# Graph attention on one core: q and k projected in the odd step, 13 of 32 score masks written into banks, the last step's end in halves

## The chip, the cores and the metric

The kernel runs on one core of a Trainium2 chip. The time is the device time of one execution in microseconds, the median of three runs.

## The reference

Eight graphs of N = 1024 nodes, embeddings of E = 128, H = 4 heads of DK = 32. `adj` is int32, one in 64 entries is 1.

```python
Q = einsum('bnd,hde->bhne', x, Wq); K, V likewise with Wk, Wv
scores = einsum('bhne,bhme->bhnm', Q, K) / sqrt(32)
scores = where(adj[:, None] > 0, scores, -inf)
attn = softmax(scores, axis=-1)
heads = einsum('bhnm,bhme->bhne', attn, V)
concat = heads.transpose(0, 2, 1, 3).reshape(B, N, E)
y = x + concat @ Wo.T + bo
out = (y - mean(y)) / sqrt(var(y) + 1e-5)
```

## The kernel before

The work is cut into 16 steps: a step is half a graph, 512 query nodes (`HALF`). An even step and the odd one behind it are one graph. In a step, 32 tiles (`TILES`) are computed, tile t being 128 key nodes (group g = t // 4) for head t % 4: scores with keys on partitions and 512 queries along the row, so that softmax's sum runs over partitions.

- **q, k, v** of a graph come from `x_t`, the transposed embeddings, by PE (L418, L425). ACT copies q and k from PSUM (`copy`, L489, into `q_hi`, `k_hi`), DVE makes the rest (`low`, L566, `q_lo`, `k_lo`), and 24 DMAs per graph (`fill_stack`, L242) lay high and low parts under each other in `q_stack` and `k_stack`, 96 rows, so that one matmul gives the product to more digits. Row 97 holds the shift.
- **The shift.** For the exponent's sake the largest masked score of each query is found first: 16 `max` jobs per step, (block c of 128 queries, head h), each two matmuls of 512 columns (L412) into one of two PSUM buffers `job`, and one DVE operation that subtracts the mask and takes the maximum (L551). `shift` transposes the maxima (DVE), stores them to DRAM and `shift_row` loads them back as row 97 of `q_stack`. The maxima of a step's blocks 1 to 3 are found in the step before it, those of block 0 in the one before that.
- **Scores.** Into one of three PSUM banks comes first the mask (0 or -1e28), then the product on top of it (L387). For most tiles PE writes the mask, as a matmul of `minus_ident` with `mask_cols` (L386). For the nine tiles in `BY_VECTOR` DVE writes it into the bank (L542, as many as fit when the bank's last reader is done). ACT takes the exponential into `probs`, a ring of four groups (L468).
- **Values.** PE multiplies a group's `probs` with `values` into `heads_acc` (L397), two groups at a time, at tiles 11, 19, 27, and the last two at tile 3 of the next step. `drain` copies the result (L473).
- **Denominators.** The probabilities of groups 0 to 3 and 4 to 7 are added up by POOL, six adds a step, `add` g (L271); then PE sums over partitions with a matmul of ones (`denoms`, L438, at tile 7 of the next step). DVE turns, inverts and turns back (L575 to L585), POOL multiplies (`divide`, L349), PE projects with Wo (L446), DVE adds residual and bias and takes the statistics (`project`, L598 to L610), ACT and POOL make the factors (`pow`), ACT normalises (`norm`, L521), SP stores.
- **Masks.** ACT makes them from the int32 adjacency, by rows for the maxima (`mask`, L498) and by columns for the scores (`mask_cols`, L507), eight operations of 1024 columns per step. Each has two input buffers, which SP loads again as soon as they are read.

The order is written out by hand. `TABLE` lists after which tile of a step each item stands; `order(s)` makes the list of a step of it, `BEFORE` and `AFTER` stand ahead of the first and behind the last step. Every engine walks the one list and issues its own part of each item, so an item's place in `TABLE` is its place on all engines and on SP's DMA queue. `job` buffers are given out in the order of the list, alternating.

```python
    (4, ("mask_cols", 1, 1)), (6, ("q",)), (6, ("copy", "q")), (7, ("low", "q")), (7, ("denoms",)),
...
BY_VECTOR = (3, 5, 8, 9, 12, 13, 16, 20, 21)
...
            if kind in ("q", "k", "v") or arg in ("q", "k", "v"):
                wanted = s % 2 == 0 and s < STEPS - 2
```

## Time and profile before

| what | value |
|---|---|
| median of three runs | 620.69 us (620.6 to 621.62) |
| the profiled execution's own time | 623.67 us |
| its span, first to last instruction | 621.7 us |
| mean granted TensorE clock | 0.956 of 2.4 GHz |
| busy: PE, DVE, ACT, POOL | 584.8, 495.9, 462.4, 463.0 us |
| moved by DMA | 106.2 MB |

The profile is that of one execution. Busy time is the union of an engine's instructions. A group row gives a line, engine, operation, output and inputs with their shapes, the count, busy time and mean of one in ns, and then the idle time in front of them with what ended it. The chain of waits goes back from the last instruction, at each step to what released it.

### The profile page before, as it was taken

How to read it: one execution, taken by the hardware profiler on the slowest of the kernel's cores; microseconds unless marked ns; L12 is line 12 of the kernel's file. 1: busy time of each engine (PE TensorE's matmuls, PEld its weight loads, DVE VectorE, ACT ScalarE, POOL GpSimd, SP SyncE). 2: the span in 40 equal slices, each digit the busy share in tenths (PEclk: the TensorE clock that was granted, in tenths of full speed). 3: DMA queues.
4: the chain of work that ended last, by engine and by line, in shares of the span. 5: the costliest groups of instructions: out<-in, count | busy, mean ns of one | idle time of the engine just before them, and what ended most of it. 6: DMA issues, size and time to landing. Idle time of an engine off the chain costs nothing.

```text
span 621.7 us, 9620 instructions
## 1 busy us (share of the span) xinstructions
PE 584.8 (94%) x3000; PEld 278.2 (45%) x3000; DVE 495.9 (80%) x909; ACT 462.4 (74%) x761; POOL 463.0 (74%) x161
## 2 busy tenths in 40 slices
PE   4499999999999999999999999999999999999793
PEld 1235444445454554455454554455454554543231
DVE  1497788988888798988988798978888798985653
ACT  3226787877888888878888788878888788887352
POOL 4000887978797988978897898978897898989310
PEclk9558999999999999999999999999999999999787
DMA  8955874578637964577737964577737964311011
GB/s 272 233 192 180 220 204 141 174 186 206 223 95 244 220 200 142 187 202 190 233 99 233 225 201 147 176 209 185 247 89 232 227 200 153 105 55 36 0 35 34
DMA packets 61314, 106.21 MB, mean 171 GB/s; under 512 B 9424, under 2 KB 26448, under 8 KB 61264
## 3 DMA queue, kind: packets, MB, share of 16 engines
q1 hardware_dynamic: 60688, 104.03, 57.6%
q10 hardware_dynamic: 576, 1.57, 1.2%
q8 instruction: 24, 0.39, 0.3%
q14 instruction: 26, 0.21, 0.1%
HBM read 75.96 MB, written 4.46 MB: 129 GB/s over the span
## 4 chain that ended last, share of the span: by engine, by line
PE 83%; POOL 5%; DVE 2%; issue 2%; ACT 1%; ACTq 0%; POOLq 0%; DVEq 0%
PE scores L387 19%; PE job L412 19%; PE heads_acc L397 18%; PE scores L386 13%; PE job L438 6%; POOL prob_sums L271 4%; PE job L418 4%; PE job L425 3%; PE job L446 2%; DVE masked_scores L551 1%; ACT y_norm L521 0%; DVE prob_sums L271 0%; DVE scores L542 0%; DVE q_lo L566 0%; POOL rstd L356 0%
## 5 line engine op out<-in xcount | busy, mean ns | idle before, releaser
L468 ACT ACTIVATE probs<-scores 128x512 f32<-128x512 f32 x512 | 281.8, 598 | 93.3 <-PE scores L387 89.8
L551 DVE CUSTOM_DVE_ANT_0 masked_scores<-job,mask 128x1024 bf16<-128x1024 f32 x256 | 305.4, 1221 | 46.6 <-PE job L412 45.0
L271 POOL TENSOR_TENSOR prob_sums<-prob_sums,probs 128x2048 f32<-128x2048 f32 x60 | 275.3, 4588 | 7.4 <-ACT probs L468 1.6
L387 PE MATMUL scores<-q_stack,k_stack 97*128 97x512 f32 x512 | 251.9, 546 | 2.8 <-DVE scores L542 2.1
L271 POOL TENSOR_TENSOR prob_sums<-probs 128x2048 f32<-128x2048 f32 x30 | 137.4, 4579 | 111.0 <-ACT probs L468 72.9
L412 PE MATMUL job<-k_stack,q_stack 96*128 96x512 f32 x512 | 179.1, 436 | 14.6 <-DMA k_stack<-k_lo 10.8
L386 PE MATMUL scores<-mask_cols,minus_ident 128*128 128x512 bf16 x368 | 144.4, 392 | 0.5 <-issue 0.3
L412 PEld LDWEIGHTS job<-k_stack,q_stack 96*128 96x128 f32 x512 | 93.0, 199 | 85.8 <-issue 47.7
L397 PE MATMUL heads_acc<-probs,values 128*32 128x512 f32 x1024 | 126.3, 604 | 0.0
L387 PEld LDWEIGHTS scores<-q_stack,k_stack 97*128 97x128 f32 x512 | 100.1, 198 | 48.7 <-ACT probs L468 35.4
L542 DVE TENSOR_SCALAR scores<-mask_cols 128x512 f32<-128x512 bf16 x144 | 97.7, 691 | 29.0 <-ACT probs L468 27.9
L498 ACT ACTIVATE mask<-adj_in,masked 128x1024 bf16<-128x1024 int32 x64 | 73.5, 1150 | 22.6 <-issue 13.3
L386 PEld LDWEIGHTS scores<-mask_cols,minus_ident 128*128 128x128 bf16 x368 | 36.0, 98 | 97.2 <-issue 56.5
L507 ACT ACTIVATE mask_cols<-adj_cols_in,masked 128x1024 bf16<-128x1024 int32 x64 | 73.7, 1153 | 4.5 <-DMA adj_cols_in<-adj_cols 4.5
L397 PEld LDWEIGHTS heads_acc<-probs,values 128*32 128x32 f32 x1024 | 27.2, 110 | 60.7 <-issue 41.8
L438 PE MATMUL job<-prob_sums,ones 128*32 128x512 f32 x256 | 35.4, 626 | 2.6 <-POOL prob_sums L271 2.6
L349 POOL TENSOR_TENSOR concat<-heads_sum,recips 128x512 f32<-128x512 f32 x15 | 21.2, 1414 | 10.5 <-DVE recips L585 10.5
L521 ACT ACTIVATE y_norm<-y,offset,rstd 128x128 f32<-128x128 f32 x64 | 26.3, 491 | 1.5 <-POOL offset L359 1.5
L418 PE MATMUL job<-x_t,wq_sb 128*128 128x512 f32 x32 | 17.1, 659 | 5.3 <-DMA wk_sb<-wk 5.1
L551 DVE DVE_READ_ACCUMULATOR2_ANT row_max<- 128x1 f32 x256 | 21.3, 83 | 0.0
L482 ACT COPY values<-job 128x1024 f32<-128x1024 f32 x8 | 8.1, 1013 | 16.3 <-PE job L425 16.3
L353 POOL TENSOR_SCALAR var_eps<-moments 128x4 f32<-128x4 f32 x16 | 3.7, 229 | 21.9 <-DVE moments L610 21.9
(41 smaller groups left out, 272.7 us busy)
## 6 DMA issues: line engine op xcount, KB each, us to landing
adj_in<-adj SPq DMA_DIRECT2D x64, 512.0 KB, 4.7
adj_cols_in<-adj_cols SPq DMA_DIRECT2D x64, 512.0 KB, 4.6
q_stack<-q_hi SPq DMA_DIRECT2D x64, 128.0 KB, 2.4
k_stack<-k_hi SPq DMA_DIRECT2D x56, 128.0 KB, 3.5
x_t<-x_cols SPq DMA_DIRECT2D x8, 512.0 KB, 6.1
q_stack<-q_lo SPq DMA_DIRECT2D x32, 128.0 KB, 2.4
x_res<-x SPq DMA_DIRECT2D x16, 256.0 KB, 5.7
out<-y_norm SPq DMA_DIRECT2D x16, 256.0 KB, 3.2
```

The lines of the kernel that those rows point to most:

```text
L271: ops.tensor_tensor(prob_sums[:, i].rearrange("p h n -> p (h n)"), before.rearrange("p h n -> p (h n)"), probs[:, g % RING].rearrange("p h ...
L386: nc.tensor.matmul(bank[:], minus_ident[:], mask_cols[:, s % 2, mt, :], start=True, stop=False)
L387: nc.tensor.matmul(bank[:], k_stack[par][:, h, mt * P:mt * P + P], q_stack[par][:, half, h, :], start=False, stop=True, skip_group_check=t ...
L397: last = nc.tensor.matmul(heads_acc[DK * h:DK * h + DK, :], values[(at // 2) % 2][:, g, DK * h:DK * h + DK], probs[:, g % RING, h, :], sta ...
L412: last = nc.tensor.matmul(job[slot][:, i * HALF:i * HALF + HALF], q_t[0:SHIFT_ROW, to % 2, h, c * P:c * P + P], k_t[0:SHIFT_ROW, h, i * HA ...
L418: last = nc.tensor.matmul(job[slot][:, i * HALF:i * HALF + HALF], (wq_sb if kind == "q" else wk_sb)[:], x_t[:, i * HALF:i * HALF + HALF], ...
L438: last = nc.tensor.matmul(job[slot][DK * h:DK * h + DK, 0:HALF], ones[:], summand[:, h, :], start=(i == 0), stop=(i == len(summands) - 1))
L468: nc.scalar.activation(probs[:, (t // H) % RING, t % H, :], scores[(s * TILES + t) % 3][:], ACT.Exp, scale=SCALE).then_inc(probs_ready, 1)
L498: nc.scalar.activation(mask[:, c, :], adj_in[:, c % 2, :], ACT.Relu, scale=-MASKED, bias=masked[:]).then_inc(masks_made, 1)
L507: nc.scalar.activation(mask_cols[:, to % 2, 2 * i:2 * i + 2, :], adj_cols_in[:, i % 2], ACT.Relu, scale=-MASKED, bias=masked[:]).then_inc( ...
L542: nc.vector.tensor_scalar(scores[(s * TILES + t) % 3][:], mask_cols[:, s % 2, t // H, :], -1.0, None, ALU.mult).then_inc(seeded, 1)
L551: nc.vector.tensor_tensor_reduce(out=masked_scores[:, slot, :], in0=job[slot][:], in1=mask[:, c, :], scale=1.0, scalar=LOWEST, op0=ALU.sub ...
```

## The change

- q and k of a graph are projected in the odd step before it (tiles 1 and 3), not in the even step (6 and 10); v stays in the even step, at tile 24 instead of 15. The stacks are filled head by head in the even step behind it, one `fill` item for each of q, k and head (tiles 2 to 14). The first two graphs' q and k come ahead of step 0 and in step 0 (`FIRST`).
- `x_t` of the next graph is loaded once v is copied (tile 24 of the even step), behind `shift_row` on SP; before, at tile 0 of the even step that used it at tile 6.
- Masks of 13 tiles are written into banks instead of 9: five by DVE (`BY_VECTOR`), eight by ACT (`BY_SCALAR`), each ACT mask for tile t + 2 behind the exponential of tile t. PE writes 19.
- POOL makes five adds a step, DVE the sixth (`VECTOR_ADDS`, group 6). The adds of the two halves count on semaphores of their own.
- `values` of the groups are items of `TABLE`: 6 and 7 at tile 3, 0 at 10, 1 and 2 at 19, 3 and 4 at 27, 5 at 28. `denoms` is at tile 8, the statistics (`stats`) apart from `project`.
- Ahead of step 0: wq and wk are loaded from ACT's queue, k's stacks from POOL's, four of the adjacency loads go out behind the stack fills, v is projected early, the maxima of blocks 0 and 1 come ahead of those of 2 and 3, and two maxima move into step 0.
- The end: the part of the last denominators that comes from groups 0 to 6 (`sums`) stands ahead of the wait for the last exponentials, POOL adds bias to the residual beforehand, projection and residual go in halves, DVE normalises two of the four blocks.

```diff
+    (0, ("mask", 1, 2)), (1, ("q",)), (1, ("copy", "q")), (2, ("fill", "q", 1)), (2, ("fill", "q", 3)),
+    (2, ("low", "q")), (3, ("k",)), (3, ("copy", "k")), (3, ("drain",)), (3, ("values", 6)), (3, ("values", 7)),
+    (3, ("fill", "k", 3)), (3, ("low", "k")), (3, ("max", 1, 1, 0)), (5, ("mask_cols", 1, 0)), (5, ("max", 1, 1, 1)),
+    (6, ("fill", "q", 0)), (7, ("fill", "k", 2)), (8, ("max", 1, 1, 2)), (8, ("denoms",)), (8, ("mask_cols", 1, 1)),
...
-BY_VECTOR = (3, 5, 8, 9, 12, 13, 16, 20, 21)
+BY_VECTOR = (5, 9, 13, 22, 29)
+
+
+VECTOR_ADDS = (6,)
+
+
+BY_SCALAR = (4, 10, 11, 12, 20, 21, 28, 30)
...
+    BEFORE = ([("adj",), ("q",), ("mask", 1, 0), ("copy", "q"), ("k",), ("mask", 1, 1), ("copy", "k"), ("low", "q"),
+               ("low", "k"), ("weights",)]
+              + [("fill", which, h) for which in "qk" for h in range(H)]
+              + [("more_adj",), ("v",), ("copy", "v"), ("mask", 1, 2), ("mask", 1, 3)]
+              + [("max", 1, c + i, h) for c in (0, 2) for h in range(H) for i in range(2)]
               + [("mask_cols", 1, i) for i in range(PAIRS)]
-              + [("max", 1, c, h) for h in range(H) for c in range(NB)]
-              + [("mask", 2, 0), ("shift",), ("shift_row",), ("max", 2, 0, 0), ("max", 2, 0, 1), ("v",), ("copy", "v")]
-              + [("max", 2, 0, 2), ("max", 2, 0, 3), ("mask", 2, 1)])
+              + [("mask", 2, 0), ("shift",), ("shift_row",), ("max", 2, 0, 0), ("max", 2, 0, 1), ("mask", 2, 1)])
+    FIRST = [(0, ("max", 1, 0, 2)), (1, ("max", 1, 0, 3)), (3, ("q",)), (3, ("copy", "q")), (3, ("low", "q")),
+             (6, ("k",)), (6, ("copy", "k")), (6, ("low", "k")), *((8 + h, ("fill", which, h)) for h in range(H) for which in "qk")]
     AFTER = ([("denoms",), ("turn", "denoms"), ("values", LAST, MT - 1), ("recip",), ("drain",), ("norm", 2)]
-             + [("divide", c) for c in range(NB)] + [("project",), ("pow",), ("norm", 1)])
...
+            if kind in ("q", "k") or kind in ("copy", "low") and arg in ("q", "k"):
+
+                wanted = s % 2 == 1 and s < STEPS - 3
+            elif kind == "fill":
+                wanted = s % 2 == 0 and 0 < s < STEPS - 2
...
-                if item == ("scores", 0) and s % 2 == 0 and s < STEPS - 2:
-
-                    sp.wait_ge(v_ready, s // 2 + 1)
-                    sp.wait_ge(hi_ready, 2 * (s // 2 + 1))
-                    sp.dma_start(x_t[:], x_cols[s // 2 + 1]).then_inc(x_loaded, 16)
-                if item[0] == "low" and (item[1] == "q" or s >= 0):
-                    fill_stack(sp, s, item[1])
+                if item == ("copy", "v") and job_graph[n] + 1 < B:
+
+                    b = job_graph[n] + 1
+                    sp.wait_ge(v_ready, b)
+                    sp.wait_ge(hi_ready, 2 * b)
+                    sp.dma_start(x_t[:], x_cols[b]).then_inc(x_loaded, 16)
...
+                if item[0] == "more_adj":
+                    for c in range(2):
+                        sp.wait_ge(masks_made, c + 1)
+                        sp.dma_start(adj_in[:, c, :], adj_blocks[c + 2]).then_inc(adj_loaded[c], 16)
                     for i in range(2):
                         sp.dma_start(adj_cols_in[:, i], adj_pairs[0, 0, i]).then_inc(adj_cols_loaded[i], 16)
...
+                if item[:2] == ("fill", "k") and s == -1:
+                    fill_stack(pool, s, *item[1:])
+                if item[0] == "add" and s < LAST and item[1] not in VECTOR_ADDS:
...
+                if item == ("denoms",) and s == STEPS:
+
+                    pool.wait_ge(res_loaded, 16 * STEPS)
+                    pool.wait_ge(weights_loaded, 48)
+                    nc.gpsimd.tensor_tensor(x_res[:], x_res[:], bo_sb[:].unsqueeze(1).broadcast_to([P, NB, E]), ALU.add
+                                            ).then_inc(res_biased, 1)
...
+                    elif t in BY_SCALAR:
+                        pe.wait_ge(seeded_by_act, s * len(BY_SCALAR) + sorted(BY_SCALAR).index(t) + 1)
...
+                    for i, summand in enumerate(summands):
+                        for h in range(H):
                             last = nc.tensor.matmul(job[slot][DK * h:DK * h + DK, 0:HALF], ones[:], summand[:, h, :],
-                                                    start=(i == 0), stop=(i == len(summands) - 1))
+                                                    start=(i == 0 and s < STEPS), stop=(i == len(summands) - 1 and kind != "sums"))
+                    if kind == "sums":
+                        return
...
+            act.dma_start(wq_sb[:], wq).then_inc(qk_weights_loaded, 16)
+            act.dma_start(wk_sb[:], wk).then_inc(qk_weights_loaded, 16)
...
+                    if t + 2 in BY_SCALAR:
+
+                        act.wait_ge(mask_cols_made, PAIRS * s + (t + 2) // H // 2 + 1)
+                        if s * TILES + t > 0:
+                            act.wait_ge(probs_ready, s * TILES + t)
+                        nc.scalar.mul(scores[(s * TILES + t + 2) % 3][:], mask_cols[:, s % 2, (t + 2) // H, :], -1.0
+                                      ).then_inc(seeded_by_act, 1)
...
+                        if s == STEPS and c % 2 == 0:
+                            if c == 0:
+                                dve.wait_ge(half_projected, 1)
+                            else:
+                                dve.wait_ge(job_full[slot], uses(n) + 1)
+                            dve.wait_ge(res_biased, 1)
+                            half = job[slot][:, c // 2 * HALF:c // 2 * HALF + 2 * E].rearrange("p (c e) -> p c e", c=2)
+                            nc.vector.tensor_tensor(y[:, c:c + 2, :], half, x_res[:, c:c + 2, :], ALU.add).then_inc(y_ready, 2)
...
+                if kind == "norm" and s == STEPS and item[1] == 1:
+                    dve.wait_ge(offset_ready, s)
+                    dve.wait_ge(stored[(s - 1) % 2], 16 * ((s - 1) // 2))
+                    for c in range(NB // 2, NB):
+                        nc.vector.tensor_scalar(y_norm[:, (s - 1) % 2, c, :], y[:, c, :], rstd[:, c:c + 1], offset[:, c:c + 1],
+                                                ALU.mult, ALU.add).then_inc(norm_ready, 1)
```

Three places show it in the instruction lists. First PE in step 1 (odd), from the denominators on. Before, with the mask matmuls of L386 (`max` is `job<-k_stack,q_stack`):

```order
L438 MATMUL job<-prob_sums,ones 32x512 x8
L387 MATMUL scores<-q_stack,k_stack 128x512 x2
L412 MATMUL job<-k_stack,q_stack 128x512 x2
L386 MATMUL scores<-mask_cols,minus_ident 128x512
L387 MATMUL scores<-q_stack,k_stack 128x512
L386 MATMUL scores<-mask_cols,minus_ident 128x512
L387 MATMUL scores<-q_stack,k_stack 128x512
L397 MATMUL heads_acc<-probs,values 32x512 x8
```

The same place in the changed kernel (L438 is now the scores matmul, L463 `max`, L492 the denominators, L448 values):

```order
L492 MATMUL job<-prob_sums,ones 32x512 x8
L438 MATMUL scores<-q_stack,k_stack 128x512 x2
L463 MATMUL job<-k_stack,q_stack 128x512 x2
L448 MATMUL heads_acc<-probs,values 32x512 x4
L438 MATMUL scores<-q_stack,k_stack 128x512
L463 MATMUL job<-k_stack,q_stack 128x512 x2
L438 MATMUL scores<-q_stack,k_stack 128x512
L463 MATMUL job<-k_stack,q_stack 128x512 x2
L438 MATMUL scores<-q_stack,k_stack 128x512
```

No mask matmul stands there for tiles 9 to 13 any more, and values come one group at a time.

Second ACT in the changed kernel, tiles 4 to 15 of the same step: L534 is the new mask into a bank, L527 the exponential, L573 `mask_cols`.

```order
L527 ACTIVATE probs<-scores 128x512 x2
L573 ACTIVATE mask_cols<-adj_cols_in,masked 128x1024
L527 ACTIVATE probs<-scores 128x512 x3
L534 ACTIVATE scores<-mask_cols 128x512
L573 ACTIVATE mask_cols<-adj_cols_in,masked 128x1024
L527 ACTIVATE probs<-scores 128x512
L534 ACTIVATE scores<-mask_cols 128x512
L527 ACTIVATE probs<-scores 128x512
L534 ACTIVATE scores<-mask_cols 128x512
L527 ACTIVATE probs<-scores 128x512 x5
```

Three of ACT's eight masks of the step come within three tiles, with a mask row among them.

Third SP's queue in the changed kernel, from the last stack fill of step 0 into step 1: L338 loads adjacency rows, L350 columns, L355 and L360 are the shift's store and load, L323 loads `x_t`.

```order
L296 DMA k_stack<-k_lo 32x1024
L338 DMA adj_in<-adj 128x1024
L355 DMA shift_dram<-shift_rows 128x32
L338 DMA adj_in<-adj 128x1024
L360 DMA q_stack<-shift_dram 1x64x32
L323 DMA x_t<-x_cols 128x1024
L350 DMA adj_cols_in<-adj_cols 128x2x512
L338 DMA adj_in<-adj 128x1024
```

Before, `x_t` went out behind `x_res`, at the start of the even step; now it stands behind the shift's way through DRAM.

## Rows read from the trace of the kernel before

**Rows 1.** The page: busy time, share of the span and instructions of each engine.

```profile
PE 584.8 (94%) x3000; PEld 278.2 (45%) x3000; DVE 495.9 (80%) x909; ACT 462.4 (74%) x761; POOL 463.0 (74%) x161
```

**Rows 2.** The page: TensorE's granted clock in 40 slices, tenths of full speed.

```profile
PEclk9558999999999999999999999999999999999787
```

**Rows 3.** Busy time by stretch: a pair of steps, then its even step.

```profile
core 0: us, PE busy (x) PEld busy (x) DVE busy (x) ACT busy (x) POOL busy (x), PEclk, DMA share, GB/s
...
251.87:289.25 37.38, 37.38 (x202) 18.70 (x201) 31.63 (x57) 30.21 (x50) 30.97 (x12) 1.00 0.77 209
...
219.60:289.20 69.60, 69.60 (x377) 33.90 (x376) 60.52 (x112) 57.47 (x96) 60.25 (x21) 1.00 0.66 191
```

**Rows 4.** The chain of waits, steps 12 to 14: start us, us, what.

```profile
506.26 0.23 PE scores L386
506.49 0.24 PE scores L387
...
510.60 0.66 PE job L412 x2
...
536.64 0.47 PE job L412 x2
...
545.66 1.95 PE job L438 x16
```

**Rows 5.** The page: groups of ACT, POOL and DVE.

```profile
L468 ACT ACTIVATE probs<-scores 128x512 f32<-128x512 f32 x512 | 281.8, 598 | 93.3 <-PE scores L387 89.8
L271 POOL TENSOR_TENSOR prob_sums<-prob_sums,probs 128x2048 f32<-128x2048 f32 x60 | 275.3, 4588 | 7.4 <-ACT probs L468 1.6
L542 DVE TENSOR_SCALAR scores<-mask_cols 128x512 f32<-128x512 bf16 x144 | 97.7, 691 | 29.0 <-ACT probs L468 27.9
```

**Rows 6.** Groups by form: DVE's adds in the last step.

```profile
L271 DVE TENSOR_TENSOR prob_sums<-probs 128x2048 f32<-128x2048 f32 x2 | 4.6, 2292 | 10.1 <-PE job L438 5.1 <-ACT probs L468 5.0
```

**Rows 7.** Timeline of ACT in step 2: start us, us, instruction.

```profile
143.28 1.16 ACT L507 ACTIVATE mask_cols<-adj_cols_in,masked 128x1024 bf16<-128x1024 int32 x1
144.32 1.64 ACT L521 ACTIVATE y_norm<-y,offset,rstd 128x128 f32<-128x128 f32 x4
145.87 2.04 ACT L468 ACTIVATE probs<-scores 128x512 f32<-128x512 f32 x4
```

**Rows 8.** Landing of x_t; SP's queue in an even step.

```profile
DMA to landing us min/median/max: 3.3/6.1/6.7
...
289.25 0.34 SPq L314 DMA_DIRECT2D shift_dram<-shift_rows  x1
293.90 0.57 SPq L319 DMA_DIRECT2D q_stack<-shift_dram  x1
```

**Rows 9.** Timeline of the head.

```profile
22.25 2.05 PE L412 MATMUL job<-k_stack,q_stack 96*128 96x512 f32 x4 [10.81 <-DMA k_stack<-k_lo]
...
44.81 0.21 DVE L561 STREAM_TRANSPOSE shift_rows<-row_max 128x32 f32<-128x32 f32 x1
...
46.49 3.79 PE L425 MATMUL job<-wv_sb,x_t 128*128 128x128 f32 x16 [0.49 <-DVE row_max L551]
...
51.99 0.39 PE L386 MATMUL scores<-mask_cols,minus_ident 128*128 128x512 bf16 x1
```

**Rows 10.** Busy time of the last step to tile 27; timeline of steps 14 and 15.

```profile
565.86:598.21 32.35, 27.04 (x123) 9.16 (x119) 15.50 (x22) 18.01 (x37) 15.27 (x7) 0.84 0.06 17
...
557.01 1.28 POOL L349 TENSOR_TENSOR concat<-heads_sum,recips 128x512 f32<-128x512 f32 x1
...
576.89 3.63 PE L438 MATMUL job<-prob_sums,ones 128*32 128x512 f32 x16 [2.58 <-POOL prob_sums L271]
...
588.83 3.23 POOL L349 TENSOR_TENSOR concat<-heads_sum,recips 128x512 f32<-128x512 f32 x1 [10.49 <-DVE recips L585]
```

**Rows 11.** Timeline of the tail.

```profile
612.80 0.70 DVE L598 TENSOR_TENSOR job<-job,x_res 128x512 f32<-128x512 f32 x1 [0.71 <-PE job L446]
613.53 0.69 DVE L600 TENSOR_TENSOR y<-job,bo_sb 128x512 f32<-128x512 f32 x1
...
617.27 1.65 ACT L521 ACTIVATE y_norm<-y,offset,rstd 128x128 f32<-128x128 f32 x4 [1.51 <-POOL offset L359]
```

176 lines of the change are left out of this document (99 added, 77 removed).

## Prediction

> **What bounds the kernel now.** I began with the busy shares and the 40 slices. PE is busy 94% of the span [rows 1], with the clock at half for most of the first tenth, at full after it, and a dip near the end [rows 2]. The table by stretch over one pair of steps says it sharper: in 69.60 us PE is busy 69.60, while DVE has 60.52, ACT 57.47 and POOL 60.25 [rows 3]. The even step takes 37.4 us of them [rows 3] and the odd one 32.2, since only the even one projects q, k and v. The chain of waits is then read for what it names: in the middle of the run every piece of it is a PE piece, with a mask matmul of 0.23 us and a scores matmul of 0.24 us in turn [rows 4]. So in the middle only PE's own work counts, as long as no other engine runs out of its 9 to 12 us of slack per pair. The two ends are different. Up to the first scores at 51.99 us PE waits for stack loads, then for DVE [rows 9]. In the last step PE has 27.04 us of work in 32.35 [rows 10], at a mean clock of 0.84, and after that comes a chain of short operations through all engines [rows 11].
>
> The sum is made against the profiled execution, 623.67 us for a span of 621.7. The median of the runs is 620.69, 3.0 below it; I take the same distance for the change.
>
> **Middle, steps 1 to 14.** A step has 23 mask matmuls now and 19 after (304 of them instead of 368 in all). 4 x 0.233 us off PE [rows 4] is 0.93 per step and 13.1 over 14 steps. Nothing else on PE's list grows: q and k move from the even to the odd step with the same matmuls, values and denominators have the same count. I count the places where PE goes from an f32 pass back to scores or max, which cost 0.19 us each (two max matmuls take 0.66 us behind values, 0.47 elsewhere [rows 4]): 15 in a pair before, 15 after. So a pair should go from 69.6 to 67.7 us, the odd step now the longer one.
>
> What pays for it: ACT writes 8 masks per step into banks. No row shows ACT doing that. The nearest are ACT operations of 512 columns: four exponentials back to back take 2.04 us, so each holds ACT for (2.04 - 0.60)/3 = 0.48 us [rows 7], and one by itself is 0.60 [rows 5]. An int32 mask row of 1024 columns holds it 1.04 us [rows 7], half of which is 0.52. I take 0.49, bounds 0.48 and 0.60. That is 16 x 0.49 = 7.8 us per pair, so ACT goes from 57.5 to 65.3 of 67.7 us, 96%. It stays under PE, but its slack falls from 12.1 to 2.4 us, and it has to sit in the right places. The Trainium skill ("ScalarE: Activation LUTs", What ACT_TABLE_LOAD costs) gives 186 ns + 0.833 ns per column and an overlap of 93 ns for neighbours, by which one is 0.52 us, a pair 0.5 us dearer and, if that all reached PE, the sum 3.4 us later; the trace's exponentials are shorter than that, and no row shows the mask form.
>
> An ACT mask for tile t+2 stands behind the exponential of tile t, so PE's scores t+2 wait for scores t, its exponential and the mask: 0.24 + about 0.4 to reach ACT + 0.60 + 0.49 + 0.1 = 1.85 us. PE's own list between those two scores is at least 1.85 us for all eight tiles when there are max jobs: for tile 11, for instance, 0.24 scores, 0.19 return, 0.47 max and 0.93 values. It just covers it. I give back 2 us over the run for places where it does not (bounds 0 and 10).
>
> DVE loses 4 masks of 0.69 us [rows 5] per step and gains one probability add of 2.29 [rows 6]: from 60.5 to 59.6 per pair, nothing. POOL loses that add, 4.59 us [rows 5], and has 51 of 67.7 us to do. Its order is add 1, 2, divide, 3, 5, then DVE's 6, then 7. From PE's list, add 5 ends 1.3 us before DVE reaches add 6 in an odd step, and add 7 ends 6.5 us into the following even step, where the denominators are due at about 7.4. No wait, but only 0.9 us of room. Stack loads are the same 24 transfers per graph, spread over 12 tiles instead of going out in a row; they are due at tile 26 and land by about 16. Middle: 13.1 - 2 = **11 us** off.
>
> **Head.** Before, the first max waits 10.8 us for stacks, until 22.25 [rows 9], because 2 MB of adjacency are in flight beside them. After, four of the six adjacency transfers go out behind the stacks, and wq and wk go out on ACT's queue. By the same issue times (q low ready at 11.3, k low at 13.7, three k transfers at 1 us each, 2.5 to 3 us landing) the first max can start near 19. POOL now issues the k transfers; no row shows its issue time. Between ACT's 0.6 and 1.3 us each, head 3 arrives between 24 and 32 us, DVE's maxima end between 39.5 and 45, and I take 41.5 against 44.8 [rows 9]. (Two maxima take 2.5 us: eight such pairs stand between 22.25 and 44.81, less 2.4 us for the first product and a gap.) From there the shift takes 3.9 us to the first scores, so 45.4, where before PE still had v (3.8 us at half clock) and two max jobs in front: 51.99 [rows 9]. That is 6.6 us. Two of these max jobs return inside step 0, and four mask matmuls leave it. What speaks against: before, the clock was at half until the v block at 46.49 to 50.3 [rows 9] and rose with it [rows 2], and v now runs near 13 us, so step 0 starts at half clock. I take **6 us** off, bounds 2 and 9.
>
> **Last step to tile 27.** Before, 32.35 us for 27.04 of PE work partly at half clock [rows 10]. PE waited for POOL's add of the step before till 576.89 [rows 10], and the denominators then ran at half clock, 3.63 us [rows 10] instead of 1.95 [rows 4]. Then seeds stood behind DVE's 2.29 us adds. After: add 7 ends about 6.5 us into the step instead of 11, and DVE has 5 seeds between its adds, not 9. PE's own list is 19 us at full clock, ACT's 19, and they alternate more than they overlap here because no max job fills the gap behind an ACT mask. I expect 26: **6 us** off, bounds 2 and 9.
>
> **Tail.** From tile 27 to the last transpose: before, 24 denominator matmuls in line behind the last exponential. After, 16 of them run before it and 8 behind: 2.4 us off. Then one add of the residual in halves instead of two of 0.70 and 0.69 [rows 11], 0.9 off with the halves overlapping projection, and the last normalisation split in two between ACT and DVE, 1.65 [rows 11] to about 0.9 us, 0.7 off. **4 us** off, bounds 2.5 and 5.5.
>
> Sum: 11 + 6 + 6 + 4 = 27, so 623.7 - 27 = 596.7 for a profiled run and **594 us** as median.
>
> **Rivals.**
> *x_t late.* The load of x_t now waits behind shift_row on SP, late in the even step, and q follows at tile 1 of the next. Counted from scores 18 of the even step: shift goes out at 7.7, v is copied at 9.6, q is due at 17.5. If the shift's store lands in 1.1 us, x_t goes out at about 10.0, and lands by 16.1 to 16.7 (6.1 median, 6.7 longest [rows 8]). If it takes 4.65 us, as in the even steps now [rows 8], x_t goes out at 12.9 and PE waits 1.5 to 2.1 us in 6 odd steps: 9 to 13 us, **604**. Against it: those slow stores followed right on 3 MB of stack loads, which now end 6 tiles earlier. 0.13.
>
> *POOL and DVE hand the sums back and forth late.* DVE stands at add 6 until POOL's add 5 is done, with a max job queued behind, and add 7 follows. A POOL operation beside a DVE add of two SBUF inputs took 3.23 us instead of 1.28 [rows 10]. With 1.95 us more on add 7, the denominators are 1.05 us late in 7 even steps: **601**. The Trainium skill ("SBUF — State Buffer", Who interferes with whom) calls it an exclusive lock in which the second one waits entirely, which this row agrees with. Against it: add 7 needs add 6, so nothing of POOL is issued beside it. 0.08.
>
> *Head gives little, ACT costs some.* POOL's issues at the long bound, slow clock in step 0, 0.6 us per ACT mask: 2 of 6 us from the head and 10 us given back, **606**. 0.11.
>
> *Lock step on ACT: slower.* If the 1.85 us is longer than PE's list, each ACT mask is paid by PE. The saving of 27 us is gone when each of 14 x 8 masks holds PE for 0.24 us. With a full 0.49 each it is 55 us: **649**. For it: ACT at 96%, mask rows of 1.16 us and normalisations of 1.64 [rows 7] stand ahead of some. Against: ACT's idle time now is nearly all waiting for scores [rows 5], and PE's blocks of values and denominators let it catch up. 0.05.
>
> That the change does not do what it says is excluded, since the instruction lists hold 64 fewer mask matmuls.
>
> **Chances.** Forecast 0.61 (585 to 600), the rivals 0.13, 0.08, 0.11 and 0.05, no net change 0.02. Range 584 to 608: it takes in the first three rivals and a forecast with most terms at their good bound. A measurement here tells about 0.2% from no change. Faster 0.93, same 0.02, slower 0.05.
>
> **What would show it.** Right: in mid run pairs of 67.5 to 68.5 us with PE at 100% and ACT near 65; mask matmuls 304; ACT masks at 0.48 to 0.6 us; first scores near 45; add 7 done before the denominators; turn of the last denominators about 9 us after tile 27. Wrong: PE idle before scores released by ACT's masks, more than 0.3 us per step; PE waiting for x_t at tile 1 of odd steps; POOL's sums as releaser of the denominators; first scores after 49; a clock at half deep into step 0.

## The result, and the profile after

The changed kernel takes **605.11 us** (median of 4 runs, 601.96 to 607.39). Beside it the kernel before took 620.64 (4 runs), a ratio of 0.9747, 95% interval 0.9699 to 0.9796. It is faster by 15.5 us, where 27 were forecast. The profiled execution was 607.39 us with a span of 605.6. The spans of the two profiled executions differ by 16.1 us, and the account below is made on these.

The page of the changed kernel: busy time and share of the span, then the granted clock in 40 slices.

```profile
PE 561.9 (93%) x2936; PEld 272.5 (45%) x2936; DVE 484.5 (80%) x862; ACT 518.3 (86%) x887; POOL 399.4 (66%) x159
...
PEclk9556799999999999999999999999999999999998
```

PE lost 22.9 us of busy time [rows 1], ACT gained 56 and POOL lost 64. The clock slices show the first oddity: they read 9, nine tenths of full speed or more, from the sixth slice on, where they did so from the fifth on before [rows 2].

The copy of a step's result out of PSUM (`drain`, L473 before and L539 after) stands at tile 3 of the next step in both kernels, and the last one behind the last step, so its start times cut the run into comparable stretches.

| from / to | before | after | difference |
|---|---|---|---|
| start to drain in step 1 | 92.76 | 102.69 | +9.9 |
| drain in step 1 to drain in step 15 | 479.75 | 465.94 | -13.8 |
| drain in step 15 to the last drain | 37.58 | 27.04 | -10.5 |
| last drain to the end of the span | 11.61 | 9.93 | -1.7 |

One correction belongs here. Graph 2's q and k now run in step 1 ahead of that first cut, and were behind it before:

```profile
96.24 1.88 PE L469 MATMUL job<-x_t,wq_sb 128*128 128x512 f32 x4
...
98.89 1.88 PE L469 MATMUL job<-x_t,wk_sb 128*128 128x512 f32 x4
```

That is 3.7 us of moved work. Net of it the stretch up to step 1's drain is 6.2 us slower, where the head was to be 6 us faster, and the middle 10.1 us faster. These are single executions: in the repeated run below the same two figures are 9.1 slower and 14.5 faster, so each is known to some 4 us, and their sum better than they are.

**The head.** Timeline of the changed kernel to its first scores, L463 being `max`, L338 and L350 the adjacency loads, L355 and L360 the shift's store and load:

```profile
20.22 2.04 PE L463 MATMUL job<-k_stack,q_stack 96*128 96x512 f32 x4 [5.85 <-DMA k_stack<-k_lo]
...
27.60 2.05 PE L463 MATMUL job<-k_stack,q_stack 96*128 96x512 f32 x4 [2.32 <-DMA q_stack<-q_hi]
...
43.98 0.21 DVE L625 STREAM_TRANSPOSE shift_rows<-row_max 128x32 f32<-128x32 f32 x1
45.33 0.34 SPq L338 DMA_DIRECT2D adj_in<-adj  x1
45.72 0.43 SPq L355 DMA_DIRECT2D shift_dram<-shift_rows  x1
51.38 0.58 SPq L360 DMA_DIRECT2D q_stack<-shift_dram  x1
...
53.51 0.59 PE L437 MATMUL scores<-mask_cols,minus_ident 128*128 128x512 bf16 x1 [8.29 <-issue]
```

The first max is 2.0 us earlier than before [rows 9], and the maxima are all found at 43.98, 0.8 us earlier. Then it goes wrong. The store of the shift goes out 1.7 us after the transpose that feeds it has begun (0.24 before [rows 9], whose store was at 45.05), since SP stands at a reload of `adj_in` first, and its load follows 5.7 us behind it. Before, store and load were 45.05 and 46.49, 1.4 us apart. Three reloads of adjacency go out just ahead of the store, at 42.98, 44.29 and 45.33; before they went out at 35.61, 36.91 and 42.32. They wait for ACT to have read their buffers, and ACT is late, since its first loads went out behind the stacks: it makes the last two column masks at 41.80 and 43.12, before at 34.43 and 35.73. PE is idle for 8.29 us and starts the scores at 53.51, 1.5 us later than before [rows 9], after a long idle time, at half clock. What that does to step 0 is in the busy time by stretch (columns as in [rows 3], the clock is the third number from the end):

```profile
40.00:53.50 13.50, 4.86 (x9) 2.02 (x9) 6.36 (x13) 4.38 (x4) 0.00 (x0) 0.50 0.55 168
53.50:58.00 4.50, 4.50 (x12) 2.75 (x13) 2.09 (x3) 2.45 (x4) 0.00 (x0) 0.57 0.46 141
58.00:68.00 10.00, 8.25 (x21) 3.50 (x20) 4.67 (x8) 5.71 (x9) 0.00 (x0) 0.83 0.50 155
```

The kernel before had 1.00 in its stretches from 52 to 58 and from 58 to 68. From the first scores to the drain in step 1 it took 40.8 us, and the changed kernel 49.2, of which 3.7 are the moved work.

**The middle.** A pair of steps, from the drain in step 8 to that in step 10, and the groups of the page that answer to [rows 5] (L534 is ACT's mask):

```profile
339.02:406.14 67.12, 67.12 (x367) 33.29 (x366) 59.13 (x106) 64.55 (x112) 51.04 (x19) 1.00 0.72 197
```

```profile
L527 ACT ACTIVATE probs<-scores 128x512 f32<-128x512 f32 x512 | 286.0, 609 | 26.1 <-PE scores L438 20.3
L310 POOL TENSOR_TENSOR prob_sums<-prob_sums,probs 128x2048 f32<-128x2048 f32 x45 | 206.4, 4586 | 73.1 <-DVE prob_sums L310 56.9
...
L437 PE MATMUL scores<-mask_cols,minus_ident 128*128 128x512 bf16 x304 | 119.5, 393 | 10.2 <-issue 8.3
...
L534 ACT ACTIVATE scores<-mask_cols 128x512 f32<-128x512 bf16 x128 | 80.9, 632 | 0.0
```

The cleanest pair takes 67.12 us where it took 69.60 [rows 3], with PE busy all of it. ACT's idle time in front of exponentials fell from 93.3 us [rows 5] to 26.1. Not every pair is that clean. This is the timeline of an even step, L564 being ACT's mask of rows and L323 the load of `x_t`:

```profile
221.16 0.34 SPq L355 DMA_DIRECT2D shift_dram<-shift_rows  x1
...
228.31 1.15 ACT L564 ACTIVATE mask<-adj_in,masked 128x1024 bf16<-128x1024 int32 x1 [1.90 <-DMA adj_in<-adj]
229.22 0.57 SPq L360 DMA_DIRECT2D q_stack<-shift_dram  x1
229.89 0.53 SPq L323 DMA_DIRECT2D x_t<-x_cols  x1
...
230.57 0.47 PE L438 MATMUL scores<-q_stack,k_stack 97*128 97x512 f32 x1 [0.71 <-ACT scores L534]
233.56 1.96 PE L469 MATMUL job<-x_t,wq_sb 128*128 128x512 f32 x4 [0.36 <-DMA x_t<-x_cols]
```

Store and load of the shift are 8.1 us apart here, `x_t` goes out behind them, and ACT waits 1.90 us for adjacency that SP issued at 221.55, which reaches PE through the mask behind it. Over the whole run PE waited 1.5 us for `x_t` (four times) and 1.5 us for ACT's masks (three times).

**The end.** The denominators of step 14 and of step 15 and the last turn:

```profile
571.00 1.92 PE L492 MATMUL job<-prob_sums,ones 128*32 128x512 f32 x16
...
591.98 1.90 PE L492 MATMUL job<-prob_sums,ones 128*32 128x512 f32 x16
...
593.70 1.04 PE L492 MATMUL job<-probs,ones 128*32 128x512 f32 x8
...
594.81 0.72 DVE L639 STREAM_TRANSPOSE denoms_turned<-job 128x512 f32<-128x512 f32 x1 [2.28 <-PE job L492]
```

The denominators of step 14 start without a wait, at full clock, 1.92 us in place of 3.63 [rows 10]. From the start of the last exponentials to the turn it is 4.38 us (590.43 to 594.81). In the kernel before it was 7.16:

```profile
602.07 1.58 ACT L468 ACTIVATE probs<-scores 128x512 f32<-128x512 f32 x3 [0.73 <-PE scores L387]
603.79 1.91 PE L438 MATMUL job<-prob_sums,ones 128*32 128x512 f32 x6
...
608.60 0.59 PE L438 MATMUL job<-probs,ones 128*32 128x512 f32 x1
609.23 0.72 DVE L575 STREAM_TRANSPOSE denoms_turned<-job 128x512 f32<-128x512 f32 x1 [4.75 <-PE job L438]
```

### The profile page after: what moved, and what is told of

Its sections match the earlier page's. It is cut to its first block and busy times, and to the rows that moved or that the text cites. A ratio compares the mean times of both kernels' runs of the same rounds, so it can differ in the third digit from the quotient of the medians.

```text
span 605.6 us, 9754 instructions
## 1 busy us (share of the span) xinstructions
PE 561.9 (93%) x2936; PEld 272.5 (45%) x2936; DVE 484.5 (80%) x862; ACT 518.3 (86%) x887; POOL 399.4 (66%) x159
## 5 line engine op out<-in xcount | busy, mean ns | idle before, releaser
L615 DVE CUSTOM_DVE_ANT_0 masked_scores<-job,mask 128x1024 bf16<-128x1024 f32 x256 | 304.8, 1219 | 42.6 <-PE job L463 36.5
L527 ACT ACTIVATE probs<-scores 128x512 f32<-128x512 f32 x512 | 286.0, 609 | 26.1 <-PE scores L438 20.3
L310 POOL TENSOR_TENSOR prob_sums<-prob_sums,probs 128x2048 f32<-128x2048 f32 x45 | 206.4, 4586 | 73.1 <-DVE prob_sums L310 56.9
L438 PE MATMUL scores<-q_stack,k_stack 97*128 97x512 f32 x512 | 242.8, 531 | 3.7 <-DVE scores L606 2.1
L463 PE MATMUL job<-k_stack,q_stack 96*128 96x512 f32 x512 | 171.3, 424 | 12.1 <-DMA k_stack<-k_lo 5.9
L438 PEld LDWEIGHTS scores<-q_stack,k_stack 97*128 97x128 f32 x512 | 98.6, 197 | 83.7 <-ACT probs L527 52.8
L437 PE MATMUL scores<-mask_cols,minus_ident 128*128 128x512 bf16 x304 | 119.5, 393 | 10.2 <-issue 8.3
L448 PE MATMUL heads_acc<-probs,values 128*32 128x512 f32 x1024 | 127.5, 603 | 0.0
L463 PEld LDWEIGHTS job<-k_stack,q_stack 96*128 96x128 f32 x512 | 99.3, 200 | 51.6 <-issue 21.7
L564 ACT ACTIVATE mask<-adj_in,masked 128x1024 bf16<-128x1024 int32 x64 | 73.8, 1155 | 23.1 <-DMA adj_in<-adj 23.1
L534 ACT ACTIVATE scores<-mask_cols 128x512 f32<-128x512 bf16 x128 | 80.9, 632 | 0.0
L573 ACT ACTIVATE mask_cols<-adj_cols_in,masked 128x1024 bf16<-128x1024 int32 x64 | 74.4, 1162 | 7.2 <-DMA adj_cols_in<-adj_cols 5.9
L606 DVE TENSOR_SCALAR scores<-mask_cols 128x512 f32<-128x512 bf16 x80 | 55.4, 693 | 19.4 <-ACT probs L527 17.6
L437 PEld LDWEIGHTS scores<-mask_cols,minus_ident 128*128 128x128 bf16 x304 | 29.7, 98 | 88.8 <-issue 69.2
L448 PEld LDWEIGHTS heads_acc<-probs,values 128*32 128x32 f32 x1024 | 25.1, 109 | 59.9 <-issue 47.8
L310 DVE TENSOR_TENSOR prob_sums<-prob_sums,probs 128x2048 f32<-128x2048 f32 x18 | 41.2, 2287 | 2.4 <-POOL prob_sums L310 2.1
L492 PE MATMUL job<-prob_sums,ones 128*32 128x512 f32 x256 | 30.8, 598 | 0.1
L630 DVE TENSOR_TENSOR q_lo<-job,q_hi 128x1024 fp32r<-128x1024 f32 x8 | 9.8, 1224 | 22.8 <-ACT q_hi L555 22.8
```

Source lines behind the costliest of these rows:

```text
L310: ops.tensor_tensor(prob_sums[:, i].rearrange("p h n -> p (h n)"), before.rearrange("p h n -> p (h n)"), probs[:, g % RING].rearrange("p h ...
L437: nc.tensor.matmul(bank[:], minus_ident[:], mask_cols[:, s % 2, mt, :], start=True, stop=False)
L438: nc.tensor.matmul(bank[:], k_stack[par][:, h, mt * P:mt * P + P], q_stack[par][:, half, h, :], start=False, stop=True, skip_group_check=t ...
L448: last = nc.tensor.matmul(heads_acc[DK * h:DK * h + DK, :], values[(at // 2) % 2][:, g, DK * h:DK * h + DK], probs[:, g % RING, h, :], sta ...
L463: last = nc.tensor.matmul(job[slot][:, i * HALF:i * HALF + HALF], q_t[0:SHIFT_ROW, to % 2, h, c * P:c * P + P], k_t[0:SHIFT_ROW, h, i * HA ...
L492: last = nc.tensor.matmul(job[slot][DK * h:DK * h + DK, 0:HALF], ones[:], summand[:, h, :], start=(i == 0 and s < STEPS), stop=(i == len(s ...
```

## The experiments

Twelve runs, in three batches: 1 to 4, 5 to 8, 9 to 12. Each batch has runs of the kernel before in it (median 621.93, 621.72 and 622.40 us), and ratios are to those. Differences to the changed kernel are to the 604.02 us of run 1, also from the later batches.

**1. The changed kernel again,** no edit, to have it beside its variants.

> The changed kernel unaltered, beside the others on the same chip. 602 to 607 us; first scores near 53.5 us, the copy of heads_sum of step 0 near 102.7, of step 13 near 538.8. How far its runs scatter says what the others can show.

604.02 us, ratio 0.9708 (0.9673 to 0.9742). The span was 604.1, and PE's wait before the first scores was 9.4 us there. In the table of four stretches its differences to before are +12.9, -18.2, -10.5 and -1.7, against +9.9, -13.8, -10.5 and -1.7 in the first profile: the same kernel lost 3 us more up to the drain in step 1 and won 4.4 more in the middle.

**2 to 4. The head.** In the second kernel the list is kept, but SP issues the shift's store and load ahead of the adjacency loads that stand before them.

```diff
+            later = [("mask_cols", 1, 2), ("mask_cols", 1, 3), ("mask", 2, 0)]
...
+                if s == -1 and item in later and not after_shift:
+                    return
+                if s == -1 and item[0] in ("shift", "shift_row"):
+                    issue(s, item, n)
+                    after_shift.append(item)
+                    for one in later[2:] if item[0] == "shift" else later[:2]:
+                        issue(s, one, n)
+                    return
```

> Ahead of step 0 SP issues the store of the shift before three loads of adjacency for the next step (one of rows, two of columns). Theory (the store stands behind 1.5 MB of loads that were issued in the 2.8 us before it): it lands in under 2.5 us instead of 5.7 and is issued 1.7 us sooner, first scores at 48 to 49 instead of 53.5, and the whole 4 to 5 us less, about 600. Rival (PE's half clock and waits in step 0 decide): the first scores come earlier but the end of step 0 does not, under 1.5 us less. Rival 2 (a store to DRAM takes this long here anyway): nothing moves.

600.09 us, ratio 0.9653 (0.9624 to 0.9682). The timeline shows both parts, L370 and L375 being store and load:

```profile
43.98 0.21 DVE L640 STREAM_TRANSPOSE shift_rows<-row_max 128x32 f32<-128x32 f32 x1
44.22 0.34 SPq L370 DMA_DIRECT2D shift_dram<-shift_rows  x1
44.90 0.35 SPq L353 DMA_DIRECT2D adj_in<-adj  x1
45.66 0.57 SPq L375 DMA_DIRECT2D q_stack<-shift_dram  x1
...
49.09 0.58 PE L452 MATMUL scores<-mask_cols,minus_ident 128*128 128x512 bf16 x1 [3.86 <-issue]
```

The store goes out 0.24 us after the transpose's start, the load 1.44 us behind it, and the first scores start 4.4 us earlier than in the changed kernel. The drain in step 1 is at 95.92 instead of 102.69. So the order on SP's queue in the head costs 4 us of the total, by the medians.

The third kernel keeps SP's order and gives PE 14 mask matmuls of no use ahead of step 0, so that it rests less before it.

```diff
+                if s == -1 and item == ("mask", 2, 1):
...
+                    for _ in range(14):
+                        nc.tensor.matmul(heads_acc[:], minus_ident[:], mask_cols[:, 0, 0, :], start=True, stop=True)
```

> Adds 14 matmuls of 512 columns on PE (into heads_acc, which nothing reads before it is started anew) in the wait for the shift's row; computes the same. Theory of the clock: the clock is at full when the first scores start, k's projection in step 0 takes 1.9 instead of 3.46 us, and the end of step 0 comes 2 to 5 us earlier. Rival (step 0 waits for DVE and ACT, not for PE's speed): the clock rises, falls again in step 0's gaps, and under 1 us is won.

604.15 us, ratio 0.9716 (0.9684 to 0.9748), the same as the changed kernel. The edit did not do what it was for. PE was done with the 14 at 50.36, waited again, and step 0 started at 54.73 and at half clock, as the first 4.5 us of it show:

```profile
54.73 0.59 PE L437 MATMUL scores<-mask_cols,minus_ident 128*128 128x512 bf16 x1 [4.37 <-issue]
```

```profile
54.73:59.20 4.47, 4.47 (x12) 2.53 (x12) 2.07 (x3) 2.23 (x3) 0.00 (x0) 0.50 0.41 143
```

The fourth has both edits, with 5 such matmuls.

> Both: the shift's store ahead of the three loads, and 5 matmuls in the shorter wait. If the two losses are separate, the gains add up to 6 to 9 us: 596 to 599.

598.95 us, ratio 0.9628 (0.9593 to 0.9662). Its interval overlaps that of the second kernel, so the gain beyond it isn't shown. It is the fastest version of the study, and it beats both kernels. PE waited 1.89 us here, the first 2 us of step 0 ran at a clock of 0.90, and from 51.3 to 53.8 it was 0.50 again.

What the clock costs can be read from the profiles together, in the stretch from the first scores to the drain in step 1, whose list on PE is the same in the last five rows:

| run | first scores | stretch, us | PE busy in it | clock in it |
|---|---|---|---|---|
| before | 51.99 | 40.8 | 39.6 | 1.00 |
| changed | 53.51 | 49.2 | 45.3 | 0.89 |
| changed, repeated | 53.54 | 52.1 | 48.0 | 0.84 |
| shift first | 49.09 | 46.8 | 42.8 | 0.94 |
| mask matmuls ahead | 54.73 | 46.7 | 42.6 | 0.95 |
| both | 49.30 | 46.0 | 41.9 | 0.96 |

In all five PE is idle for 3.9 to 4.1 us, and the whole difference is in its busy time, which goes with the clock: busy time times clock is 40 us each time. By this, an estimate, the clock takes 5 us of that stretch in the changed kernel and 8 in its repetition. One profile each can't tell an edit's share of that from chance: the two profiles of the same kernel are 2.9 us apart.

**5. Four ACT masks instead of eight.**

```diff
-BY_SCALAR = (4, 10, 11, 12, 20, 21, 28, 30)
+BY_SCALAR = (4, 11, 20, 28)
```

> Four ACT masks per step instead of eight; PE writes 23 masks again as in the kernel before, DVE 5. Theory (a PE-bound middle in which every mask matmul costs its 0.233 us): 4 x 0.233 x 15.5 = 14.5 us more than the changed kernel, about 619, ACT idle for scores instead. Rival (the ACT masks hold PE up by their chain): half of it or less, under 8 us more.

611.38 us, ratio 0.9831 (0.9808 to 0.9854), 7.4 us slower than the changed kernel. The table by stretch of one pair:

```profile
238.97:307.87 68.90, 68.90 (x369) 33.95 (x376) 59.09 (x107) 61.31 (x103) 51.04 (x19) 1.00 0.65 193
```

PE is busy all of it. Against the clean pair of 67.12 us eight masks are 1.78 us, 0.22 us each: a mask on ACT is worth the whole mask matmul that it replaces. But here every pair is 68.9 (from the drain in step 2 on: 68.92, 68.90, 68.90, 68.90, 68.90), while the changed kernel's are 67.94, 69.40, 67.80, 67.12 and 68.43. With four masks fewer, ACT has the slack to absorb a late adjacency load: it waits 2.19 us for one at 229.92, and that pair is 68.90 like the others. With eight it hasn't, and the mean gain per pair in that profile is 0.8 us of the 1.78 (1.5 in the repeated run, with pairs of 67.16 to 67.67). This run says one thing more. PE writes 23 masks a step in it, as many as in the kernel before, and yet its pair is 0.7 us under the 69.60 of before. Some other part of the change brings that; no run separates which.

**6. The kernel before, with four ACT masks** added to its nine by DVE, nothing else.

```diff
+BY_SCALAR = (4, 11, 19, 28)
```

(with the wait in PE's scores and the mask behind the exponential, as in the change)

> The kernel before with four ACT masks per step (tiles 4, 11, 19, 28) and nothing else: PE's mask matmuls 368 to 304 as in the change. Theory: 0.93 us per step off, 12 to 14.5 us, about 607. Rival (ACT masks are only free together with the spread values and the moved q and k): under 7 us off.

629.28 us, ratio 1.0113 (1.0086 to 1.0140). Slower than before. The waits of PE (us in all, times, longest), then the busy time of one pair:

```profile
PE scores L391 <- ACT scores L478: 13.7, 25, 1.1
```

```profile
236.19:306.78 70.59, 68.92 (x362) 33.46 (x367) 60.30 (x113) 61.11 (x105) 60.29 (x21) 1.00 0.63 188
```

PE's busy time is less than before in the pair (69.6 to 68.9) and the pair takes 70.59, since it waits for ACT's mask. ACT is 87% busy there, so it isn't short of time; its slack lies in other places, as run 10 tests.

**7. POOL makes all six adds again.**

```diff
-VECTOR_ADDS = (6,)
+VECTOR_ADDS = ()
```

> POOL makes all six probability adds, DVE none. Theory (the sixth add on DVE is what brings the sums in time): add 7 ends about 4.6 - 2.3 = 2 to 4 us later, denominators at tile 8 wait for POOL in the even steps and in the last one, 8 to 20 us more than the changed kernel. Rival (POOL has room in the middle and only the last step pays): 2 to 5 us more, all of it in the last step.

606.96 us, ratio 0.9776 (0.9745 to 0.9807), 2.9 us slower than the changed kernel. From the drain in step 15 to the last one it takes 30.7 us instead of 27.0. The timeline at the denominators of step 14 shows what PE waits for:

```profile
574.47 3.22 PE L492 MATMUL job<-prob_sums,ones 128*32 128x512 f32 x16 [2.52 <-POOL prob_sums L310]
```

In the middle PE waits for POOL's sums once in every even step, 0.32 to 0.36 us each in seven waits, and the cleanest pair is 67.4 us. So DVE's add pays mostly in the last step, and by 2.5 us in the middle.

**8. The shift's load at tile 27** instead of 24, which puts `x_t` ahead of it on SP.

```diff
-    (24, ("v",)), (24, ("divide",)), (24, ("project",)), (24, ("shift_row",)), (24, ("copy", "v")),
+    (24, ("v",)), (24, ("divide",)), (24, ("project",)), (24, ("copy", "v")),
...
-    (27, ("stats",)), (27, ("values", 4)), (28, ("max", 2, 0, 1)), (28, ("max", 2, 0, 2)), (28, ("mask_cols", 1, 3)),
+    (27, ("stats",)), (27, ("values", 4)), (27, ("shift_row",)), (28, ("max", 2, 0, 1)), (28, ("max", 2, 0, 2)), (28, ("mask_cols", 1, 3)),
```

> SP's load of the shift's row moved from tile 24 to behind tile 27's items, so that the load of x_t and two adjacency loads do not stand behind its wait, 5 to 8 us in even steps. Theory (SP's standing still delays adjacency and x_t, and that costs the middle what varies from pair to pair): the pairs come down to 67.1 us throughout, 3 to 6 us less. Rival (the row then comes late for the first scores of the odd step): 2 to 6 us more. Rival 2: the wait is covered, within 1 us.

629.06 us, ratio 1.0104 (1.0066 to 1.0142), 25 us slower than the changed kernel. The profiled execution is the slowest of the six, 635.66 us; the other five lie between 625.40 and 632.53, 23 us slower by their median. The waits of PE:

```profile
PE scores L437 <- issue: 16.9, 13, 1.8
PE scores L438 <- issue: 8.9, 1, 8.9
...
PE scores L437 <- DMA q_stack<-shift_dram: 2.2, 1, 2.2
```

PE waits at the first scores of every step from 1 to 14, 17 us in 13 waits and 2.2 once more (the 8.9 is the head's). The profile names the load of the row of shifts as what ended only one of them; the others stand at the same place. The expectation gave 2 to 6 us for this rival, and its theory 3 to 6 us of gain, so the size was missed. The rest isn't split, also because that one profile has a mean clock of 0.938, where the other five executions have 0.943 to 0.958.

**9. The last denominators in one piece:** all 24 matmuls behind the last exponentials.

```diff
-            if j == TILES - 1 and s == LAST:
-                items.append(("sums",))
...
-                                                    start=(i == 0 and s < STEPS), stop=(i == len(summands) - 1 and kind != "sums"))
+                                                    start=(i == 0), stop=(i == len(summands) - 1 and kind != "sums"))
```

> The changed kernel with the last denominators in one piece again: all 24 matmuls behind the last exponentials, in place of 16 ahead of them and 8 behind. My prediction's tail term says that 16 matmuls go back onto the path that sets the end: tail up by 2.4 us, total 607.0 against the changed kernel's 604 to 605, ratio to the kernel before about 0.975. The rival is that PE's wait for the last exponentials is shorter than these 16 matmuls, or that they run no faster there, so that less than 1 us comes back (605). Theory: last exponential to DVE's turn of the denominators grows from about 3 to over 5 us.

604.92 us, ratio 0.9720 (0.9689 to 0.9752), no difference to the changed kernel. Its timeline at the end (L522 the last exponentials, L441 values of group 6, L487 the denominators):

```profile
588.46 1.57 ACT L522 ACTIVATE probs<-scores 128x512 f32<-128x512 f32 x3 [0.34 <-PE scores L431]
...
589.14 1.06 PE L441 MATMUL heads_acc<-probs,values 128*32 128x512 f32 x8
...
590.18 1.92 PE L487 MATMUL job<-prob_sums,ones 128*32 128x512 f32 x16
...
591.89 1.07 PE L487 MATMUL job<-probs,ones 128*32 128x512 f32 x8
...
593.02 0.72 DVE L634 STREAM_TRANSPOSE denoms_turned<-job 128x512 f32<-128x512 f32 x1 [2.45 <-PE job L487]
```

From the start of the last three exponentials to the turn it is 4.56 us, in the changed kernel 4.38 (from 590.43 to 594.81). PE is busy with the values of group 6 while the last exponentials run, in both. When they are done at 590.03, PE has 24 matmuls to do either way. They take 2.8 us (590.18 to 592.96), and the 24 of the kernel before took 5.4 (603.79 to 609.19). This run keeps another edit of the change to that loop: all four heads of a summand come in turn, where the kernel before took all summands of a head first. By the diff it is the one difference left between the two lists of 24, so it is the likely cause of the shorter stretch; no run has it alone.

**10. Values in pairs of groups,** as the kernel before has them, everything else of the change kept.

```diff
-    (9, ("fill", "k", 0)), (9, ("turn", "denoms")), (10, ("max", 1, 1, 3)), (10, ("values", 0)),
-    (11, ("max", 1, 2, 0)), (11, ("fill", "q", 2)), (12, ("max", 1, 2, 1)), (14, ("fill", "k", 1)),
+    (9, ("fill", "k", 0)), (9, ("turn", "denoms")), (10, ("max", 1, 1, 3)),
+    (11, ("values", 0)), (11, ("values", 1)), (11, ("max", 1, 2, 0)), (11, ("fill", "q", 2)), (12, ("max", 1, 2, 1)), (14, ("fill", "k", 1)),
...
-    (19, ("max", 1, 3, 1)), (19, ("values", 1)), (19, ("values", 2)), (19, ("add", 1)), (19, ("norm", 2)),
+    (19, ("max", 1, 3, 1)), (19, ("values", 2)), (19, ("values", 3)), (19, ("add", 1)), (19, ("norm", 2)),
...
-    (24, ("mask_cols", 1, 2)), (26, ("max", 2, 0, 0)), (26, ("add", 3)), (27, ("mask", 2, 1)), (27, ("values", 3)),
-    (27, ("stats",)), (27, ("values", 4)), (28, ("max", 2, 0, 1)), (28, ("max", 2, 0, 2)), (28, ("mask_cols", 1, 3)),
-    (28, ("values", 5)), (28, ("add", 5)), (29, ("add", 6)), (30, ("add", 7)), (31, ("pow",)), (31, ("max", 2, 0, 3)),
+    (24, ("mask_cols", 1, 2)), (26, ("max", 2, 0, 0)), (26, ("add", 3)), (27, ("mask", 2, 1)), (27, ("values", 4)),
+    (27, ("stats",)), (27, ("values", 5)), (28, ("max", 2, 0, 1)), (28, ("max", 2, 0, 2)), (28, ("mask_cols", 1, 3)),
+    (28, ("add", 5)), (29, ("add", 6)), (30, ("add", 7)), (31, ("pow",)), (31, ("max", 2, 0, 3)),
```

> The changed kernel with the values products in pairs of groups again (0 and 1 at tile 11, 2 and 3 at 19, 4 and 5 at 27, 6 and 7 at 3 of the next step), all else kept: 13 masks by ACT and DVE, the same list otherwise. Four ACT masks in the kernel before made it 7.6 us slower. Theory: they cost there because PE had nothing long between scores t and scores t+2 where ACT had to fit exponential and mask, and the change's own way of standing one values product between tiles 9 to 13 and between 27 and 30 is what covers 8 masks. Then pairing them brings PE waits for ACT's masks at tiles 12, 20, 21, 28 and 30 of 0.2 to 0.9 us each: pairs of 68.5 to 70.5 us instead of 67.2, total 614 to 628. The rival: the place of the values products hardly matters, since the max jobs cover the masks; pairs of 67.2 to 67.6, total 604 to 607.

628.52 us, ratio 1.0089 (1.0058 to 1.0121), 24 us slower, with PE's work unchanged. The pair from the drain in step 5 to that in step 7 takes 70.13 us. The waits of PE over the run, then from the timeline ACT's mask ahead of one such wait and the matmul that waited:

```profile
PE scores L438 <- ACT scores L534: 20.0, 33, 1.0
```

```profile
253.78 0.64 ACT L534 ACTIVATE scores<-mask_cols 128x512 f32<-128x512 bf16 x1
...
254.56 0.47 PE L438 MATMUL scores<-q_stack,k_stack 97*128 97x512 f32 x1 [0.73 <-ACT scores L534]
254.96 1.50 PE L448 MATMUL heads_acc<-probs,values 128*32 128x512 f32 x12
```

PE waits 0.73 us for a mask, and right behind that the values start, 1.50 us and more of work that could have covered it. In the changed kernel a values product of one group stands between tiles 10 and 11, where this wait was, and this wait isn't there. The other waits stand some 20 us later in a step, where groups 3 to 5 were moved as well. Values products one or a few tiles away from their place cost more than the whole change brings. The run moves all of them at once, so it doesn't say what each place is worth.

**11 and 12. More DVE masks,** on the fastest version.

```diff
-BY_VECTOR = (5, 9, 13, 22, 29)
+BY_VECTOR = (5, 9, 13, 16, 22, 29)
```

> The version with the shift's store ahead of the adjacency loads and PE kept busy ahead of step 0 (598.95 us), and a sixth mask per step by DVE, tile 16. PE is busy all of a clean pair of 67.2 us and DVE only 59. Theory that only PE's own list bounds the middle: 14 to 15 mask matmuls of 0.233 us less, 3.3 us, so 595.7 and pairs of 66.7. The rival: ACT is at 64.6 of 67.2 and the places of the masks are full, so that a shorter PE list only turns into waits: 598 to 600.

614.18 us, ratio 0.9842 (0.9804 to 0.9879), 15 us slower than without the sixth. DVE and PE around tile 16 (L635 the maximum, L626 DVE's mask), then PE's waits:

```profile
243.54 1.22 DVE L635 CUSTOM_DVE_ANT_0 masked_scores<-job,mask 128x1024 bf16<-128x1024 f32 x1
...
244.69 0.69 DVE L626 TENSOR_SCALAR scores<-mask_cols 128x512 f32<-128x512 bf16 x1
...
245.52 0.47 PE L453 MATMUL scores<-q_stack,k_stack 97*128 97x512 f32 x1 [0.74 <-DVE scores L626]
```

```profile
PE scores L453 <- DVE scores L626: 15.6, 17, 2.3
```

The mask stands behind a maximum of 1.22 us on DVE, and PE loses 0.74 us for the 0.23 it saves. DVE was busy 59 of 67 us per pair, so again the busy share didn't tell; that another place would have served is not shown. With tile 8 as well:

```diff
-BY_VECTOR = (5, 9, 13, 22, 29)
+BY_VECTOR = (5, 8, 9, 13, 16, 22, 29)
```

> As the run with six DVE masks per step, with a seventh, tile 8: DVE goes to about 62 us of a pair. By PE's list alone 592.5 us and pairs of 66.3. By the rival, that ACT, at 64.6 us per pair, and DVE's order leave no room for a shorter PE list: over 598, with PE waiting for DVE's masks or for max buffers.

631.77 us, ratio 1.0160 (1.0127 to 1.0193). Its profiled execution took 1349 us against 630 to 636 for the other five. The median of these five is 631.21, a further 17 us, and the ratio is theirs. The trace is that of the 1349 us and isn't used, so where PE waits with tile 8 isn't shown.

## Why the prediction was right or wrong

The direction and the range held, the size did not: -27 us forecast, -16.1 between the spans. The range was wide enough to hold a head that failed. By its own steps:

- **Head, forecast -6, measured +6.2** (+9.1 in the repeated run). This is the step that failed. It is 12.2 us off, and the whole forecast 10.9, as the other terms together gave a little more than they promised. Its working holds roughly up to the maxima: first max at 20.22 for 19, maxima done at 43.98 for 41.5 (POOL issued its loads at 0.49 us each, but q's fills went out slowly on SP, and PE waited 2.32 us for q at 27.60). What failed was "From there the shift takes 3.9 us to the first scores". That number was taken over from before without asking what stands on SP's queue now. From the transpose on it took 9.5 us: 1.7 to the store, 1.5 more than before, since SP stood at a reload, and 5.7 from store to load, behind three adjacency reloads on the same queue. The loads that were put behind the stacks had landed by then, but they had made ACT's masks late, and so these reloads. So the first scores came at 53.51 for 45.4, 8.1 us off. Shift first gives back 4.4 us of this in its profile and 4 us in the medians.
- **Half clock in step 0** is the rest of the head's miss. I named it as "what speaks against" and priced it only as a bound. Net of the moved work the stretch from the first scores to the drain in step 1 is 4.7 us longer than before. The clock in it was 0.89 for 1.00, which by the table above is worth 5 us. PE was also idle 2.7 us longer there, with a wait of 1.77 us for a mask by DVE, while four mask matmuls fewer per step work the other way. Giving PE work ahead of step 0 did not hold the clock up, so no variant of the change shows step 0 at full clock, and how much of the 5 us an edit could win stays open.
- **Middle, forecast -11, measured -10.1** (-14.5 in the repeated run). The mechanism is right: clean pairs with PE busy all the time, 304 mask matmuls, and each mask on ACT worth the matmul it replaces. That the first profile hits the number is luck. Two misses cancel in it. A clean pair is 67.12 us and not 67.7, as it gains 0.7 us beside the masks (run 5) that have no term in the sum. And the pairs are not all clean: the five listed in run 5 are together 5.1 us above the cleanest (1.2 in the repeated run), where 2 were given back. In the worst of them PE waited for a mask by ACT behind late adjacency and for `x_t`; it is not a lock step on ACT. An ACT mask holds the engine 0.52 us (277.38 to the next start at 277.90, and 278.37 to 278.90), where I took 0.49. The Trainium skill ("ScalarE: Activation LUTs", What ACT_TABLE_LOAD costs) gives 0.52, and here the trace agrees with the page. It cost nothing in a clean pair, as ACT stayed under PE at 64.6 of 67.1 us.
- **Why ACT's masks fit** was argued too simply. I counted 1.85 us of list for tile 11 with 0.93 of values in it (the terms add up to 1.83, as those of the chain do), and said that it "just covers it". Run 10 shows how much hangs on that: with the values in pairs PE waits 33 times, 20 us in all. The rival of the lock step at 5% was thus what the same masks do in another list, in part in run 6 and more so in run 10.
- **Last step and tail, forecast -10 together, measured -12.2.** The stretch from the drain in step 15 to the start of the last exponentials gave 7.8 (6 forecast, to a cut a little earlier). Of the tail's terms the 2.4 for the split denominators came out as 2.8, but not for the reason given: run 9 undoes the split and loses nothing. I had counted 16 matmuls off the path without asking whether PE was free ahead of the last exponentials. What made the stretch shorter was most likely the order of heads and summands, an edit that the prediction does not price. That the number fits is luck. The two other terms, 0.9 and 0.7, gave 1.7 from the turn to the end. The denominators of step 14 without a wait and at full clock were right, and run 7 prices DVE's add at 3.7 us in that place (2.9 us in the medians of the whole).
- **The rivals.** `x_t` late: PE waited 1.5 us for it, not 9 to 13; the 8.1 us between store and load came, but there was room. POOL and DVE late: POOL waited 56.9 us for DVE's add, and the denominators none. "Head gives little, ACT costs some", 606 us, came closest to the result, but its reasons are not what happened: a clean pair shows no cost of ACT, and the head gave less than nothing.
